# Routing weights of the last mixture block kept in fp32 rows and broadcast by DMA

**Profiler page.** How to read it: one execution, slowest core, us unless ns; L and a number is a source line. 1 busy time by engine, 2 the same in 40 slices (tenths; PEclk the granted TensorE clock), 3 DMA queues, 4 the chain that set the end, 5 groups by cost and what they waited for, 6 DMA issues and landing times.

```text
span 1038.6 us, 15787 instructions
## 1 busy us (share of the span) xinstructions
PE 965.0 (93%) x5405; PEld 610.3 (59%) x5405; DVE 747.4 (72%) x1196; ACT 622.7 (60%) x1054; POOL 198.8 (19%) x151
## 2 busy tenths in 40 slices
PE   9899889998898979898998899999898999999997
PEld 5567546665355435465455477777345777777775
DVE  4566537776787586695686677776547888888897
ACT  5356525555555544665554455555476778888887
POOL 0111032321000000000100523331310333433340
PEclk9999999999999999999999999999999999999999
DMA  9000000110000000000000100101103138888872
GB/s 354 1 1 0 1 15 32 45 53 1 1 2 1 1 1 0 1 2 1 2 2 2 54 27 27 54 0 41 41 1 92 51 92 229 228 219 223 225 219 82
DMA packets 20244, 62.87 MB, mean 61 GB/s; under 512 B 3424, under 2 KB 4832, under 8 KB 19936
## 3 DMA queue, kind: packets, MB, share of 16 engines
q1 hardware_dynamic: 20192, 62.17, 20.6%
HBM read 61.11 MB, written 1.05 MB: 60 GB/s over the span
## 4 chain that ended last, share of the span: by engine, by line
PE 71%; DVE 17%; ACT 9%; issue 2%; DVEq 0%; POOL 0%; ACTq 0%; POOLq 0%
PE ps L662 14%; PE ps L664 13%; PE ps L663 13%; PE ps L511 3%; PE ps L503 3%; PE ps L205 2%; PE ps L528 2%; PE ps L522 2%; ACT arena L1423 2%; ACT rstd L223 2%; ACT rstd L226 1%; DVE arena L635 1%; PE ps L1062 1%; PE ps L1113 1%; DVE arena L639 1%
## 5 line engine op out<-in xcount | busy, mean ns | idle before, releaser
L662 PE MATMUL ps<-parts 128*128 128x512 f32 (+2 forms) x608 | 261.5, 430 | 8.8 <-DVE parts L876 4.0
L664 PE MATMUL ps<-parts 128*128 128x512 f32 (+2 forms) x608 | 239.3, 394 | 0.0
L663 PE MATMUL ps<-parts 128*128 128x512 f32 (+2 forms) x608 | 238.9, 393 | 0.0
L692 ACT ACTIVATE parts<-ps 128x512 fp32r<-128x512 f32 (+1 forms) x256 | 153.2, 598 | 113.2 <-DVE ps L881 71.2
L696 DVE TENSOR_TENSOR parts<-ps,parts 128x512 fp32r<-128x512 f32 (+1 forms) x256 | 174.9, 683 | 5.1 <-ACT parts L692 4.6
L662 PEld LDWEIGHTS ps<-parts 128*128 128x128 f32 (+2 forms) x608 | 112.8, 186 | 75.3 <-DVE ps L1986 25.1
L680 POOL TENSOR_TENSOR parts<-ring,zeros 128x1024 fp32r<-128x1024 f32 (+4 forms) x52 | 73.2, 1421 | 414.1 <-PE ps L664 276.6
L664 PEld LDWEIGHTS ps<-parts 128*128 128x128 f32 (+2 forms) x608 | 112.4, 185 | 28.2
L663 PEld LDWEIGHTS ps<-parts 128*128 128x128 f32 (+2 forms) x608 | 113.0, 186 | 18.7
L881 DVE TENSOR_TENSOR ps<-arena,ps 112x512 f32<-112x512 f32 (+1 forms) x96 | 66.8, 696 | 54.4 <-PE ps L664 52.1
L1986 DVE TENSOR_TENSOR ps<-ps,arena 128x512 f32<-128x512 f32 x128 | 89.5, 700 | 19.2 <-DVE parts L696 11.7
(11 more groups left out here) (357 smaller groups left out, 1287.4 us busy)
## 6 DMA issues: line engine op xcount, KB each, us to landing
arena<-m_comb SPq DMA_DIRECT2D x128, 256.0 KB, 4.1
ring<-m_in SPq DMA_DIRECT2D x20, 512.0 KB, 5.0
ring<-m_up_in SPq DMA_DIRECT2D x8, 448.0 KB, 3.4
pack<-pack_in SPq DMA_DIRECT2D x1, 2058.5 KB, 10.6
ring<-m_up_in SPq DMA_DIRECT2D x8, 256.0 KB, 2.6
ring<-m_down_in SPq DMA_DIRECT2D x8, 224.0 KB, 3.4
pack<-pack_in SPq DMA_DIRECT2D x1, 1149.5 KB, 13.7
ring<-m_down_in SPq DMA_DIRECT2D x8, 128.0 KB, 2.5
```

What stands on the lines that cost most here:

```text
L662: nc.tensor.matmul(dst, w_high, x_high, start=start, stop=False, skip_group_check=True)
L663: nc.tensor.matmul(dst, w_high, x_low, start=False, stop=False, skip_group_check=True)
L664: return nc.tensor.matmul(dst, w_low, x_high, start=False, stop=stop, skip_group_check=True)
L692: nc.scalar.activation(m_hh[0:rows, p], ps[0:rows, src, :], ACT.Copy).then_inc(R(t, "_hh"), 1)
```

**Timings so far.**

- time, median of 3 (range): 1041.76 us (1040.39 to 1047.69)
- profiled execution: time, span: 1040.44 us, 1038.6 us
- TensorE matmul busy: 965.0 us (93%)
- VectorE busy: 747.4 us (72%)
- ScalarE busy: 622.7 us (60%)
- GpSimd busy: 198.8 us (19%)
- TensorE's share of the chain that ended last: 71%
- granted clock, mean of the execution: 0.989
- broadcasts of routing weights: count, size, median time to landing: 128, 256.0 KB, 4.1 us

**Reference program.**

```python
def _L3_ffn_ref(hidden_states, router_w, expert_bias, w_gate, w_down, w_gate_shared, w_down_shared):
    x = hidden_states.reshape(-1, H)
    logits = x @ router_w.T + expert_bias[None, :]
    probs = jax.nn.sigmoid(logits)
    top_w, top_idx = jax.lax.top_k(probs, TOP_K)              # 8 of 160
    top_w = top_w / (jnp.sum(top_w, axis=-1, keepdims=True) + 1e-09)
    top_w = top_w * ROUTED_SCALE
    combine = jnp.zeros((T, NUM_EXPERTS), dtype=x.dtype)
    combine = combine.at[jnp.arange(T)[:, None], top_idx].set(top_w)
    h1 = jax.nn.silu(jnp.einsum('th,eih->eti', x, w_gate))
    h1w = h1 * combine.T[:, :, None]
    routed = jnp.einsum('eti,ehi->th', h1w, w_down)
    shared = jax.nn.silu(x @ w_gate_shared.T) @ w_down_shared.T
    return (routed + shared).reshape(B, S, H)
```

**Modification.** The weights of each token are no longer split into three bf16 parts. They are transposed in fp32 (experts 0 to 127 and 128 to 159 apart), copied from PSUM into fp32 rows, and all 160 rows are stored to DRAM by two DMAs. Only the first two pairs get their weights from a selection matmul, now in fp32; all others, from the third pair on, get them by broadcasting DMAs. The pairs are taken in their natural order, the leading loops of two groups become one unrolled group, and two constants (640 and 128 KB) are not loaded any more, while one of 128 KB is added to the packed one. Shortened:

```diff
@@ -30,12 +30,8 @@
 E = 8
 NE, TOPK = 160, 8
 GROUPS, CHUNKS = 10, 8
-SETS = 4
-SETE = NE // SETS
+SLOTS = 4
 LEAD = 2
-SENT = tuple(range(CHUNKS))
-SLOTS = 4
-ROWS3 = 2 * len(SENT) * (GROUPS - LEAD)
 EPS = 1e-5
 VAR_DOWN = 2.0 ** -64
 ROUND = 1.5 * 2.0 ** 23
...
-    ("m3_router", NE), ("m3_sgate", 64), ("m3_sdown", P), ("m3_bias", NE),
+    ("m3_router", NE), ("m3_sgate", 64), ("m3_sdown", P), ("m3_bias", NE), ("m3_lead", LEAD * P),
...
-def program(nc, xT_in, ctxT_in, ctx_in, mask_in, pack_in, sel8_in, sel160_in, rows3_in, caus_in, identb_in,
+def program(nc, xT_in, ctxT_in, ctx_in, mask_in, pack_in, sel8_in, caus_in, identb_in,
             m0_up_in, m0_down_in, m2_up_in, m2_down_in, m3_in, out):
     ctx = ExitStack()
-    m3_comb = nc.dram_tensor("m3_comb", (ROWS3, T), F32, kind="Internal").ap()
+    m3_comb = nc.dram_tensor("m3_comb", (NE, T), F32, kind="Internal").ap()
     with ctx:
         def sb(name, shape, dt=F32):
             return ctx.enter_context(nc.sbuf_tensor(name, shape, dt))
...
@@ -406,12 +400,12 @@
         t_s = A(2624, B)
         t_w = A(2688, B, NE)
         t_scaled = A(3968, B, NE)
-        t_parts = A(5248, B * SETS * P // 2).bitcast(BF16).rearrange("p (b s c) -> p b s c", b=B, s=SETS)
-        t_combT = A(7296, SETS * T // 2).bitcast(BF16).rearrange("p (s t) -> p s t", s=SETS)
+        t_rows = A(5248, T)
+        t_last = A(6272, T)
         t_sg = A(23424, 2, HALF)
         t_sh = A(24448, T)
         t_c = A(0, SLOTS, T)
-        t_comb = A(25472, T)
+
 
         def bankb(n):
...
@@ -950,8 +944,6 @@
             sp.dma_start(identb[:, :], identb_in).then_inc(S("consts"), 16)
             sp.dma_start(sel8[:, :], sel8_in).then_inc(S("consts"), 16)
             sp.dma_start(caus[:, :], caus_in).then_inc(S("consts"), 16)
-            sp.dma_start(sel160[:, :], sel160_in).then_inc(S("consts"), 16)
-            sp.dma_start(rows3[:, :, :].rearrange("p a e -> p (a e)"), rows3_in).then_inc(S("consts"), 16)
             load_piece(2)
             sp.dma_start(mask8[:, :], mask_in).then_inc(S("mask_loaded"), 16)
             for n in range(3, len(PIECES)):
@@ -968,33 +960,35 @@
                 waits(sp, "m3")("_split", n - 1)
                 load(n, slot)
 
-            def send(i, k):
-
-                for half_rows in range(2):
-                    row = 2 * (len(SENT) * (i - LEAD) + k) + half_rows
-                    sp.dma_start(t_c[64 * half_rows:64 * half_rows + 64, k % SLOTS, :],
-                                 m3_comb[bass.ds(row, 1), :].to_broadcast([64, T])).then_inc(R("m3", f"_c{k % SLOTS}"), 16)
+            def send(q, slot):
+
+                for k in range(2):
+                    sp.dma_start(t_c[64 * k:64 * k + 64, slot, :],
+                                 m3_comb[bass.ds(2 * q + k, 1), :].to_broadcast([64, T])).then_inc(R("m3", f"_c{slot}"), 16)
 
             load(0, 0)
             load(1, 1)
             next_load(2, 0)
             next_load(3, 1)
-            waits(sp, "m3")("_wT", SETS + 2)
-            sp.dma_start(m3_comb, t_comb[0:ROWS3, :]).then_inc(S("m3_stored"), 16)
-            sp.wait_ge(S("m3_stored"), 16)
-            for slot in range(SLOTS):
-                send(LEAD, slot)
-            for n in range(4, 2 * LEAD + 2):
-                next_load(n, n % 2)
-            with sp.Fori(LEAD, GROUPS - 1) as i:
+            sp.wait_ge(S("m3_rows"), 2)
+            waits(sp, "m3")("_wT", 2)
+            sp.dma_start(m3_comb[0:P, :], t_rows).then_inc(S("m3_stored"), 16)
+            sp.dma_start(m3_comb[P:NE, :], t_last[0:NE - P, :]).then_inc(S("m3_stored"), 16)
+            sp.wait_ge(S("m3_stored"), 32)
+            for q in range(LEAD, LEAD + SLOTS):
+                send(q, q % SLOTS)
+            for q in range(LEAD, CHUNKS):
+                waits(sp, "m3")("_hid", 2 * q + 2)
+                send(q + SLOTS, q % SLOTS)
+            with sp.Fori(1, GROUPS - 1) as i:
                 for j in range(CHUNKS):
                     if j % 4 == 0:
                         next_load(2 * i + 2 + j // 4, j // 4)
                     waits(sp, "m3")("_hid", 2 * (CHUNKS * i + j) + 2)
-                    send(i + (j + SLOTS) // CHUNKS, (j + SLOTS) % CHUNKS)
-            for j in range(CHUNKS - SLOTS):
-                waits(sp, "m3")("_hid", 2 * (CHUNKS * (GROUPS - 1) + j) + 2)
-                send(GROUPS - 1, j + SLOTS)
+                    send(CHUNKS * i + j + SLOTS, j % SLOTS)
+            for q in range(CHUNKS * (GROUPS - 1), CHUNKS * GROUPS - SLOTS):
+                waits(sp, "m3")("_hid", 2 * q + 2)
+                send(q + SLOTS, q % SLOTS)
             for p in range(2):
                 sp.wait_ge(S("x_ready"), 2 * (LAYERS - 1) + p + 1)
                 sp.dma_start(half(out, p), half(xT, p)).then_inc(S("stored"), 16)
 
 
             piece(pe, "m0_router")
-            pe.wait_ge(S("consts"), 80)
+            pe.wait_ge(S("consts"), 48)
             wait_x(pe, 2)
             route_tensor(pe, "m0", xT, 15)
             mix_tensor(pe, "m0", M0_CH, M0_ROWS)
@@ -1338,9 +1332,8 @@
                     wait("_hid", n - 1)
                 mm3(bank(2 + p), *weights(j, 0), half(m_xh, p), half(m_xl, p), True, True).then_inc(R("m3", "_gate"), 1)
 
-            def spread(i, j, p):
-                mm(bank(4 + p), sel160[:, bass.ds((10 * (j // 4) + i) * P, P)], half(t_combT[:, j % SETS, :], p),
-                   start=True, stop=True).then_inc(R("m3", "_spread"), 1)
+            def spread(j, p):
+                mm(bank(4 + p), W("m3_lead", j * P, P), half(t_rows, p), start=True, stop=True).then_inc(R("m3", "_spread"), 1)
 
             def down(j, p, n, final):
                 wait("_hl", n + 1)
@@ -1352,38 +1345,31 @@
                     j, p = (u + 3) // 2, (u + 1) % 2
                     if j < CHUNKS:
                         gate(i, j, p, n + 3)
-                        if j not in SENT or isinstance(i, int) and i < LEAD:
-                            spread(i, j, p)
+                        if isinstance(i, int) and i == 0 and j < LEAD:
+                            spread(j, p)
                     elif not final:
                         gate(i + 1, j - CHUNKS, p, n + 3)
-                        if j - CHUNKS not in SENT or isinstance(i, int) and i + 1 < LEAD:
-                            spread(i + 1, j - CHUNKS, p)
                     down(u // 2, u % 2, n, final and u >= 2 * CHUNKS - 2)
 
             wait("_xl", 2)
             pe.wait_ge(S("m3_route"), 3)
             for p in range(2):
                 gate(0, 0, p, p)
-            fill(12, 7)
-            for s in range(SETS):
-                wait("_parts", 2 * SETS + s + 1)
-                for b in range(B):
-                    ins = nc.tensor.transpose(bankb(4 + s)[:, b * P:(b + 1) * P], t_parts[:, b, s, :], identb[:, :])
+            for p in range(2):
+                pe.wait_ge(S("m3_route"), 4 + p + 1)
+                for b in range(HB * p, HB * (p + 1)):
+                    nc.tensor.transpose(ps[:, 4 + p, (b % HB) * P:(b % HB + 1) * P], t_w[:, b, 0:P], ident)
+                for b in range(HB * p, HB * (p + 1)):
+                    ins = nc.tensor.transpose(ps[0:NE - P, 6 + p, (b % HB) * P:(b % HB + 1) * P], t_w[:, b, P:NE], ident)
                 ins.then_inc(R("m3", "_wturned"), 1)
-            for p in range(2):
-                wait("_wT", p + 1)
-                spread(0, 0, p)
-            wait("_wT", SETS)
-            sets = sorted({j % SETS for j in SENT})
-            for p in range(2):
-                for k in sets:
-                    ins = mm(ps[0:ROWS3, 6 + p, :], rows3[:, k, :], half(t_combT[:, k, :], p), start=(k == sets[0]), stop=(k == sets[-1]))
-                ins.then_inc(R("m3", "_wturned"), 1)
+            pe.wait_ge(S("m3_rows"), 1)
+            spread(0, 0)
+            wait("_wT", 1)
+            spread(0, 1)
             gate(0, 1, 0, 2)
-            spread(0, 1, 0)
-            for i in range(LEAD):
-                body(i, False)
-            with pe.Fori(LEAD, GROUPS - 1) as i:
+            spread(1, 0)
+            body(0, False)
+            with pe.Fori(1, GROUPS - 1) as i:
                 body(i, False)
             body(GROUPS - 1, True)
             residual_norm_tensor(pe, 11)
@@ -1566,12 +1552,6 @@
             act.wait_ge(S("m3_route"), 4)
             for b in range(HB):
                 A_(t_scaled[:, b, :], t_p[:, b, :], ACT.Copy, scale=t_s[:, b:b + 1]).then_inc(S("m3_prob"), 1)
-            waits(act, "m3")("_pad", 1)
-            for k in range(3):
-                for s in range(SETS):
-                    act.wait_ge(S("m3_route"), 4 + SETS * k + s + 1)
-                    A_(t_parts[:, :, s, k:3 * SETE:3], t_w[:, :, s * SETE:(s + 1) * SETE], ACT.Copy).then_inc(R("m3", "_parts"), 1)
-
             def m3_silu(n, p, sent):
                 waits(act, "m3")("_gate", n + 1)
                 A_(bank(2 + p) if sent else t_sg[:, p], bank(2 + p), ACT.Silu).then_inc(R("m3", "_silu"), 1)
@@ -1583,25 +1563,22 @@
 
```

(104 more changed lines are left out.)

**Forecast.** Until the first multiply a chain from masks through copies, transposes and selections bounds the last block, then TensorE's matmuls. From 1041 us, -5.8 - 4.9 + 1.4 + 1.1 = -8.2 us gives 1032.8 us, between 1028.5 and 1037.5.

**After the run.** Run time went down by 0.86%.

The changed kernel takes 1034.01 us (median of 6, 1030.81 to 1037.97) against 1041.65 us of the kernel before (median of 6, 1040.39 to 1047.69): ratio 0.9914, 95% interval 0.9886 to 0.9941. The profiled execution took 1034.80 us with a span of 1033.0 us, against 1038.6 us before.

What follows compares the result with a forecast made beforehand.

Steps and rivals of the forecast that it cites:

- The selections: Leading pairs of the last block: 28 of 32 half-pair selection matmuls go, 0.17 us each, -4.9 us.
- The front: Last block, masks to first multiply: shorter chain, sixteen fp32 transposes at 3.9 us; first multiply from 793.26 to 787.5, -5.8 us.
- The fp32 selections: First two pairs: four remaining selections become fp32, two take 1.9 us, not 0.5; second pair's follow the first multiply: +1.4 us.
- The new wait: Third pair: store 2.6 us, broadcast 4.1, second half issued 0.6 later; weights at 794.8, engines ready near 793.7: +1.1 us.
- a way to lose the gain: Last block: loads land some 5 us later, TensorE at lower clock 6 us more; about 1043 us; chance of slower 0.04.

Runs made afterwards that it cites:

- second series: The changed kernel run again without any edit: median 1035.16 us of 10, ratio 0.9923 to the kernel before.
- a kernel with the same earlier blocks: Changed kernel with the third and fourth pair multiplied by rows in SBUF, not broadcast ones: median 1029.97 us of 4, ratio 0.9878 to the kernel before.

**Why the prediction came true, and where its terms were off.**

The main cause of the gain is the shorter chain from VectorE's masks, which pick each token's routing weights, to the first multiply of the last block: it went from 12.30 to 4.20 us, -8.1 us. With the old bf16 chain put back alone (masks in four quarters, twelve ScalarE copies, eight subtractions, the filler matmuls), the first multiply came 11.88 us after the mask again and the stretch from the first mask to the end grew by 7.25 us. The second cause is the removal of 28 selection matmuls. Counting the 160 multiplies by routing weights from 0, one for each half pair (two experts, half of the tokens), the stretch from multiply 4 to multiply 32 took 5.4 us less; with 28 idle selections put back into the changed kernel, it took 45.16 instead of 39.97 us. Against these two stand 3.3 us of new cost in the first four half pairs and 0.7 us in the later ones. Together that is -9.5 us from the first mask to the end.

The prediction was a sum of four terms from 1041 us: -5.8, -4.9, +1.4 and +1.1, that is -8.2 us to 1032.8 us, with a range of 1028.5 to 1037.5. (The selections' term is written as 28 x 0.17, which is 4.8; from the rows, 1.62 less 1.44 us, it is 5.0.) Measured were 1034.01 and, in a second series, 1035.16 us. Term by term:

- **The front, forecast at -5.8 us, was -8.1 us.** The mechanism was right (the first multiply waits for a chain of VectorE, ScalarE, TensorE and copies, and that chain is cut), but one size in it was wrong. The sixteen fp32 transposes were costed at 3.9 us, by doubling the 1.9 us of eight fp32 products of 128x128. A product appears in the trace as two records, a transpose as one: in the changed kernel the sixteen ran from 785.74 to 787.71 us, 1.97 us, or 0.12 us each, half of a product's 0.24. That is 1.9 us of the 2.3 us missed. The Trainium skill's page "TensorE: Matmul & The Clock Gate", section "Terms", says that transpose_mode is "4× faster for FP32"; this trace shows a factor of two against an fp32 product as this kernel issues it, and no run here shows another.
- **The selections, forecast at -4.9 us, were -5.4 us in one trace and -5.2 us in the other.** Seven matmuls for each half pair made TensorE the pace (1.61 us); without the seventh the pace was 1.34 us for the first twelve half pairs and 1.48 us for the next sixteen. The forecast took 1.44 us, the pace between 900 and 950 us, for all of them, but that is a pace inside TensorE's loop, and the first twelve are outside it.
- **The fp32 selections, forecast at +1.4 us, were about +1.1 us.** With the third and fourth pair multiplied by rows in SBUF, so that nothing waits for a broadcast there, the fifth multiply came 6.22 us after the first, against 5.08 us in the kernel before. In the changed kernel the third and fourth multiply waited 0.66 and 0.27 us for these selections. They were not changed back alone, so the 1.1 us is a difference of two stretches and no more.
- **The new wait, forecast at +1.1 us, was about 2.0 us.** The third pair needs its weights stored to DRAM and broadcast back. With the third and fourth pair taken from rows in SBUF, that is without their broadcasts, the fifth multiply came 1.95 us earlier, and nothing of it was given back later. Two things were sized too small. From the store's issue at 789.10 to the first load at 792.29 it took 3.2 us, not 2.6: the store is now two DMAs, the second issued 0.39 us behind the first, and each took 2.8 us to land where the one before took 2.6. And the weights were used at 797.4, 4.5 us after the second half's issue at about 792.9, where the forecast had the median of all broadcasts, 4.1 us. Why this one took longer was not tested. The Trainium skill's page "DMA: Bandwidth & Descriptors", section "Anatomy of one DMA — SWDGE (gpsimd) path", ascribes most of a DMA's fixed cost to the receipt from the target memory and says that writes to HBM delay it most; no run here separates the receipt, and these DMAs were issued by SyncE.
- **Not in the sum: +0.74 us** over multiplies 32 to 159. It stands in all five traces with the changed order of pairs (183.7 to 183.9 us against 183.17 us in the one trace of the kernel before). It comes in equal parts: in six of the seven groups of 16 half pairs that are in the loops of both kernels, a group took 23.39 us in place of 23.27, while the last fifteen steps, outside TensorE's loop, took 20.15 us in both. It was not tested what makes it; the order of the pairs and the loops' bounds changed together.
- **Not in the sum: the clock of earlier blocks.** The changed part alone became 9.5 us shorter, and the fastest executions agree: 1030.75 us against 1040.39 us, 9.6 us. The medians show 7.6 and 6.7 us, because in many executions of the changed kernel blocks that it does not touch ran longer at half clock: in the profiled one the last block's masks began 3.9 us later. That this is no steady cost of the change is shown by a kernel with the same earlier blocks whose masks began only 1.2 us later than before. Whether the changed kernel falls into such patterns more often than the old one is open: the times of both spread by 9.4 us, but its median over 10 executions lies 4.4 us above its lowest, and that of the kernel before, over 25, only 1.3 us.

The prediction also named a way to lose the gain: broadcasts that land some 5 us late, and a clock that falls for 6 us more because the twelve filler matmuls are gone. The fall of the clock did not come: TensorE went from the expert matmuls straight to the transposes and its granted clock stayed at 1.00 from 784 to 794 us. It was the old chain that had the fall, behind a gap that the fillers did not cover: 2.08 us of idle TensorE, then 0.50 from 788 to 790 us. The late broadcasts came, but cost 2 us and not 5. That the measured 1034.01 us lies only 1.2 us from the forecast 1032.8 is in part luck, because the errors had opposite signs: 2.3 us too little gain was forecast for the front, 0.5 too little for the selections and 0.3 us too much cost for the fp32 ones, against 0.9 us too little cost for the wait, 0.7 for the later pairs and the clock of the earlier blocks.

**What to carry to other kernels.**

A chain of small format conversions at the head of a phase costs its whole length when every later engine waits for its end; here doing without the bf16 split shortened it by 8.1 us, while the two fp32 selections behind the first multiply cost about 1.1 us (the two ahead of it are inside the 4.20 us that are left). Before moving data from a matmul to a DMA, lay the store, the load and the first use on one time axis: with two leading pairs the broadcast came 2 us late, and this wait was not made up in the phase behind it, whose pace TensorE sets. Where runs differ by the clock in parts that a change does not touch, cut both traces at the same instructions and compare the stretches, which here repeated within 0.1 us (248.14 and 248.20) while medians moved by more than 1 us.

**What the runs showed of the hardware that was not expected.**

- An fp32 transpose of 128x128 through TensorE takes 0.12 us, one record, at full clock; an fp32 product of the same size takes 0.24 us and two. Transposes of 128x32 take as long as those of 128x128 (0.60 us for four of either).
- In the changed kernel, behind the wait for the first broadcast, half pairs followed each other at 1.34 us for twelve of them, and at 1.36 us in the kernel that did not wait there, so this is no catching up. Those in the loops took 1.48 and then 1.46 us, and the last fifteen, in all six traces, 1.34 us again (20.15 to 20.17 us). The first and the last group are the ones that stand outside the loops. The traffic of the broadcasts does not explain the difference: the DMA share was 1.03 from 799 to 813 us, at the faster pace, and 0.82 from 840 to 863 us, at the slower. Whether the loop itself is the cause was not tested.
- In the kernel before, TensorE was idle for 2.08 us, and its clock was 0.50 from 788 to 790 us, soon after it had begun its transposes at 786.68. With the old chain put back, the idle time was 3.62 us and the clock fell again (0.69, then 0.50) during the same sixteen fp32 transposes that kept 1.00 in the changed kernel, where 0.29 us of idle time stood ahead of them. So the gap, and not the transposes alone, goes with the fall; whether ordinary matmuls behind such a gap would fall too, no run here shows. The Trainium skill's page "TensorE: Matmul & The Clock Gate", section "Part 4: PE-mode transpose", says that "HAM K=8/8 doesn't engage", that is, that the full clock is not reached, for transposes; here sixteen of them, 2 us long, kept it, and no run here shows a longer row of them.
